# Attention loop of a transformer block: output projection ahead of the transposed sums, the router's count one step later, fewer instructions between linked router operations

## The edit

`project_out` of the unit before now stands ahead of `turn_sums` in step 3 of every unit. The router's count, with what VectorE does on its result (`assign`, `slots`), moves from step 0 to step 1 of unit 6. `link` no longer puts a semaphore instruction of VectorE behind its wait, except at two places in `order`; `stand_alone` is `eng.sem_inc(s.s_passed, 1)`, and nothing waits for `s_passed`.

```diff
--- before.py
+++ after.py
@@ -458,9 +458,10 @@
         self.ch = Chain(dve, self.S["chain"])
         self.ch.enter(0, g, self.LINKS)
 
-    def link(self, ins):
+    def link(self, ins, alone=False):
         self.ch.link(ins)
-        stand_alone(self.ch.eng, self.s)
+        if alone:
+            stand_alone(self.ch.eng, self.s)
 
     def statistics(self, dve, g):
         nc, tmp, stats = self.nc, self.tmp, self.stats
@@ -530,10 +531,10 @@
         self.link(nc.vector.tensor_reduce(red[:, 1, :], self.ex[:, :, :], AX_X, ALU.add))
         self.link(nc.vector.reciprocal(red[:, 2, :], red[:, 1, :]))
         self.link(nc.vector.tensor_tensor(self.pr[:, :, :], self.ex[:, :, :],
-                                          red[:, 2, :].unsqueeze(2).to_broadcast(wide), ALU.mult))
+                                          red[:, 2, :].unsqueeze(2).to_broadcast(wide), ALU.mult), alone=True)
         for t in range(SB_TILES):
             ins = nc.vector.max(self.top[:, t, :], self.pr[:, t, :])
-        self.link(ins)
+        self.link(ins, alone=True)
 
     def choose(self, dve, g):
 
@@ -736,7 +737,7 @@
             u = CHUNKS * sb + c
             return u, u + 2, (c + 2) % CHUNKS, (sb if c + 2 < CHUNKS else sb + 1)
 
-        ROOT, TURN, LOGITS, EXPS, COUNT = (2, 2), (3, 2), (4, 0), (4, 1), (6, 0)
+        ROOT, TURN, LOGITS, EXPS, COUNT = (2, 2), (3, 2), (4, 0), (4, 1), (6, 1)
         few = ps[:, 0, 2 * P:2 * P + SB_TILES * EXPERTS]
 
         def whole(x):
@@ -874,8 +875,8 @@
                                 pe.wait_ge(S["xs"], START + vsb + 1)
                             project_v(v, vc)
                         if b == 3:
+                            project_out(u - 1, (c - 1) % CHUNKS, sb)
                             turn_sums(u)
-                            project_out(u - 1, (c - 1) % CHUNKS, sb)
                         values(c, b, u, G)
 
             turn(0, False)
```

## What the kernel has to compute

```python
def reference(...):
    x = L0_attn_a_hidden_states
    x = x + _L0_attn_a_ref(_layernorm(x, axis=-1), L0_attn_a_Wq, ...)   # window attention
    x = x + _L0_ffn_ref(_layernorm(x, axis=-1), L0_ffn_w_router, ...)   # experts
    x = x + _L0_attn_b_ref(_layernorm(x, axis=-1), L0_attn_b_W)         # full attention
    x = x + _L0_ffn_ref(_layernorm(x, axis=-1), L0_ffn_w_router, ...)
    return x
...
    # window attention, the part that the change touches
    q = _apply_rope(proj(Wq, bq))
    k = _apply_rope(proj(Wk, bk))
    v = proj(Wv, bv)
    scores = jnp.einsum('bhnqd,bhnkd->bhnqk', qb, kcat) * scale
    attn = jax.nn.softmax(scores, axis=-1)
    ctx = jnp.einsum('bhnqk,bhnkd->bhnqd', attn, vcat)
    return merged @ Wo.T + bo
...
    # router of the experts
    logits = xf @ w_router
    probs = jax.nn.softmax(logits, axis=-1)
    topk_w, topk_idx = jax.lax.top_k(probs, TOP_K)
```

## Baseline

| | before |
|---|---|
| median time of 3 runs, us | 1650.35 |
| lowest and highest, us | 1648.68, 1656.4 |
| the profiled execution's own time, us | 1654.07 |
| its span in the profile, us | 1652.3 |
| TensorE (PE) busy, of the span | 1296.9 us, 78% |
| VectorE (DVE) busy | 1046.4 us, 63% |
| ScalarE (ACT) busy | 915.1 us, 55% |
| GpSimd (POOL) busy | 782.1 us, 47% |
| mean granted TensorE clock | 0.897 of full speed |

### Profiler output for the unedited kernel

The page is one execution under the profiler, slowest core; times in us unless marked ns, Lnnn a source line. Parts: engine busy times, 40 slices in busy tenths (PEclk is TensorE's granted clock), DMA queues, the critical chain, the costliest instruction groups (busy, mean ns, idle before and its releaser), DMA issues. The chain is left out here.

```text
span 1652.3 us, 35398 instructions
## 1 busy us (share of the span) xinstructions
PE 1296.9 (78%) x9684; PEld 1011.8 (61%) x9684; DVE 1046.4 (63%) x3737; ACT 915.1 (55%) x2319; POOL 782.1 (47%) x808
## 2 busy tenths in 40 slices
PE   0699999999999899999981878916989944188891
PEld 0466666666666666666650878913775843187891
DVE  5666766767667677676764455555886877244563
ACT  1377767767667676767751444513866844044450
POOL 4356657666576756757662344510000007633451
PEclk9799999999999999999995888957999975588896
DMA  5799992000000000000003212140000001122115
GB/s 185 130 208 207 205 207 44 1 9 5 1 14 0 14 1 7 8 1 14 1 10 121 60 56 60 54 103 0 2 1 0 0 5 53 47 63 57 58 57 153
DMA packets 129385, 91.77 MB, mean 56 GB/s; under 512 B 9115, under 2 KB 122030, under 8 KB 128992
## 3 DMA queue, kind: packets, MB, share of 16 engines
q1 hardware_dynamic: 118848, 71.32, 20.3%
q0 software_dynamic: 9248, 16.94, 3.1%
q10 hardware_dynamic: 1152, 2.13, 0.4%
HBM read 30.86 MB, written 61.64 MB: 56 GB/s over the span
## 5 line engine op out<-in xcount | busy, mean ns | idle before, releaser
L969 DVE CUSTOM_DVE_ANT_0 sc<-ps,mask 128x256 f32<-128x256 f32 x518 | 198.5, 420 | 182.5 <-PE ps L784 172.5
L1119 POOL TENSOR_TENSOR rot<-rot,sin 128x512 f32<-128x512 f32 x132 | 179.6, 1360 | 234.8 <-DVE rot L978 234.8
L891 ACT ACTIVATE sc<-sc,mx 128x256 f32<-128x256 f32 x516 | 256.8, 501 | 22.1 <-DVE mx L969 13.2
L1264 POOL DMA_INDIRECT yt<-yo,xt x160 | 160.1, 1001 | 200.5 <-DVE yo L1364 172.5
L899 ACT COPY pT<-pt 128x512 f32<-128x512 f32 x257 | 150.3, 585 | 161.0 <-PE pt L794 151.6
L784 PE MATMUL ps<-K,Q 64*128 64x256 f32 x1036 | 189.7, 433 | 3.7 <-DVE mx L969 2.8
L422 POOL DMA_INDIRECT xg<-xw,slot x64 | 62.1, 970 | 243.1 <-DVE slot L284 225.4
L1324 ACT ACTIVATE hT<-ph,b 128x256 f32<-128x256 f32 x320 | 125.5, 475 | 88.9 <-PE ph L1287 88.9
L794 PE MATMUL pt<-ident,sc 128*128 128x128 f32 x1028 | 171.9, 291 | 0.0
L807 PE MATMUL po<-pT,V 128*64 128x128 f32 x2048 | 171.5, 289 | 0.0
L1305 PE MATMUL py<-w2s,hT 128*128 128x128 f32 x1280 | 161.3, 281 | 1.3 <-ACT hT L1324 1.2
(11 more groups left out here) (261 smaller groups left out, 2922.9 us busy)
## 6 DMA issues: line engine op xcount, KB each, us to landing
xg<-zeros SPq DMA_DIRECT2D x76, 520.0 KB, 9.9
xt<-xg SPq DMA_DIRECT2D x80, 130.0 KB, 2.1
got<-yt SPq DMA_DIRECT2D x32, 256.0 KB, 5.3
yt<-yo,xt POOLq DMA_INDIRECT x160, 2.3
x<-in_hidden SPq DMA_DIRECT2D x8, 256.0 KB, 8.3
w<-in_w SPq DMA_DIRECT2D x1, 2048.0 KB, 8.8
out_x<-x SPq DMA_DIRECT2D x8, 256.0 KB, 4.3
cos<-in_cos SPq DMA_DIRECT2D x1, 1024.0 KB, 7.3
```

What stands on the lines that cost most here:

```text
L891: nc.scalar.activation(sc[:, b, h, :], sc[:, b, h, :], ACT.Exp, scale=-1.0, bias=mx[:, b, h:h + 1], accum_out=ls[:, c % 2, b, h:h + 1]).th ...
L969: nc.vector.tensor_tensor_reduce(sc[:, b, h, :], ps[:, h, 0:2 * P], (mask0 if b == 0 else mask)[:, :], -float(HD) ** -0.5, 3e38, ALU.add, ...
L1119: nc.gpsimd.tensor_tensor(rot[:, which, :], rot[:, which, :], s.sin[:, pos(sb)], ALU.mult).then_inc(S["pool"], 1)
L1264: nc.gpsimd.indirect_dma_start(out=s.yt, out_offset=bass.IndirectOffsetOnAxis(ap=xt[:, k, r, HID:HID + 1].bitcast(U32), axis=0), in_=yo[:, ...
```

## On the chip

New time over old: 0.984, so faster.

The changed kernel takes 1626.47 us (median of 4 runs, 1625.06 to 1630.27) against 1653.38 us for the kernel before in the same comparison (1648.68 to 1658.37). The ratio is 0.984 with a 95% interval of 0.9803 to 0.9878: 27 us faster. The profiled executions have spans of 1652.3 and 1624.4 us, 27.9 us apart.

A forecast was written before the change was run, and what follows sets the result against it. TensorE was taken to set the attention loop's pace, so only removing its waits gains time: 27 + 10 + 2 = 39 us, less 1 us for late copies, 1650 - 38 = 1612 us, range 1601 to 1630.

The forecast's parts named there:

- 27 us for the wait that the output projection covers: Attention loop: projection put ahead covers the transposed sums' wait for GpSimd's spread sums; 27 of 29.7 us gained.
- 1 us for the later copies: Attention loop: sums reach `pj` about 1.06 us later, delaying the Q projection in few units; 1 us lost.
- 10 us for the count: Attention loop: count one step later avoids waiting for VectorE's last accumulation; 10 of 10.8 us in 7 groups gained.
- nothing for the links inside the loop: Attention loop: 19 dropped semaphore instructions per group cost VectorE little where it has slack; no gain counted.
- 2 us behind the loop only: Last group's router behind the loop: dropped semaphore instructions count there, where the wait is 6.0 us; 2 us gained.
- The prediction's strongest rival: Attention loop: denser TensorE's clock falls from 0.98 to 0.90, costing about 65 us, total 1677 us; slower overall given 0.03.
- the 36 predicted for it: Attention loop: 27 us for the covered wait plus 10 us for the count, less 1 us for late copies.

## Looking back

### Why the prediction was right, and where its sum was wrong

Predicted were 1612 us (1601 to 1630) and a gain of 38 us; measured were 1626.47 us and a gain of 27 us. The direction and the main cause were right; the prices of four steps were not: 27 us for the wait that the output projection covers, 1 us for the later copies, 10 us for the count and nothing for the links inside the loop.

**The main cause.** TensorE sets the pace in the attention loop (98.26 us busy of 105 before, 100.98 after), and its largest wait was that of the transposes of the inverted sums for GpSimd's spread sums: 29.7 us in 60 units. With the output projection in front, they are ready in time, and the wait is 0.4 us. With this move alone, and nothing else changed, the kernel took 1640.54 us against 1656.06 us, 15.5 us of gain, the wait fell from 29.7 to 5.2 us, and a group of the loop took 96.94 instead of 98.96 us. The shorter links alone gave about as much, 11 us of the kernel and 2.10 us a group (below); the two times are too close to rank the parts (ratios to the kernel before of 0.9871 to 0.9943 and 0.9899 to 0.9952).

**The term of 27 us for this wait was too high.** The wait went as predicted, 0.5 us in step 3 of an ordinary unit (3.64 to 3.14 us). What the prediction left out is that TensorE, once it no longer waits there, arrives earlier at places where another engine sets the time: with the move alone the wait at the count rose from 10.8 to 17.1 us and that for VectorE's maxima from 2.8 to 9.0 us, and 1 us a group went back at the start of each group (next paragraph). In place of 27 us the move gave 2.02 us a group, 14 us in seven groups, and some 4 us more in the first group.

**The term of 1 us for late copies was too small, and its place was another.** The prediction let the sums reach their buffer 1.06 us later and feared for the next Q projection, which waits for their copy, in few units. That projection has no such wait: the copy of the sums ended at 400.92 us (400.34 + 0.58) in the unit looked at, the Q projection started at 402.85 us. But the later copy makes ScalarE itself late. At the start of a group, and of several of its other units, it now ends 0.1 to 0.2 us behind the start of the next unit's first scores, where it ended 0.7 to 0.8 us ahead of it. In the middle of a group ScalarE goes on at once and nothing is lost. At the start of a group it stands idle for 2.07 to 2.40 us between this copy and its next exponentials, in the middle groups of every trace, before the change as well, and then TensorE waits for it. The start of a group before (ScalarE's copy, the scores, ScalarE's exponentials; TensorE doesn't wait):

```profile
466.31 0.58 ACT L921 COPY rT<-pj 128x512 f32<-128x512 f32 x1 [0.99 <-PE pj L815]
...
467.69 0.70 PE L784 MATMUL ps<-K,Q 64*128 64x256 f32 x4
...
469.30 0.51 ACT L891 ACTIVATE sc<-sc,mx 128x256 f32<-128x256 f32 x1 [2.40 <-DVE mx L969]
```

and after, with the waits of the transposes and of the K projection behind it:

```profile
450.16 0.58 ACT L922 COPY rT<-pj 128x512 f32<-128x512 f32 x1 [0.74 <-PE pj L816]
...
450.64 0.70 PE L785 MATMUL ps<-K,Q 64*128 64x256 f32 x4
...
452.91 0.51 ACT L892 ACTIVATE sc<-sc,mx 128x256 f32<-128x256 f32 x1 [2.17 <-DVE mx L970]
...
454.06 0.66 PE L795 MATMUL pt<-ident,sc 128*128 128x128 f32 x4 [0.20 <-ACT sc L892]
...
455.11 0.50 PE L755 MATMUL pj<-xh,wkh 128*128 x1 [0.40 <-ACT lin L906]
```

The first two steps of a group take 5.90 us instead of 5.02 us, and 6.06 us with the projection's move alone: 0.9 to 1.0 us a group, where the sum had 1 us in all. The profile puts ScalarE's pause down to VectorE's maxima, but the maxima that these exponentials need were finished before the copy. The loop over the groups turns in this place; that the turn is the pause is read from the program and not shown by a run.

**The term of 10 us for the count was wrong.** The prediction took the wait at the count (10.8 us) as removed by one step of delay. It turned into others: 5.0 us at the count, now for VectorE's maxima, and a rise from 2.8 to 15.8 us for the scores' wait on the maxima. The five steps from the last accumulation to behind the slots took 19.33 us before and 19.32 us after. The move alone gave 3 us (1653.06 against 1656.06 us), and its absence beside the other two parts cost 0.4 to 0.7 us a group, 3 to 5 us in seven. The cause is GpSimd. In their new place VectorE's slot operations fall under the rotation of Q: the first product took 1.26 us (0.18 before) and the cast 1.05 us (0.17 before), and the maxima that TensorE waits for stand behind them. The timeline of the changed kernel, where the first product ends with the first GpSimd operation and the cast with the second:

```profile
431.39 1.38 POOL L1120 TENSOR_TENSOR rot<-rot,sin 128x512 f32<-128x512 f32 x1 [5.06 <-DVE rot L979]
...
431.57 1.25 DVE L578 TENSOR_TENSOR r_picked<-r_hot,r_place 128x32 f32<-128x32 f32 x1
...
432.98 1.26 POOL L1127 TENSOR_TENSOR Q<-lin,rot 128x512 f32<-128x512 f32 x1 [0.20 <-POOL rot L1120]
433.22 1.05 DVE L581 CAST r_slot<-r_slotf 128x8 uint32<-128x8 f32 x1
...
434.73 1.04 PE L785 MATMUL ps<-K,Q 64*128 64x256 f32 x4 [1.48 <-DVE mx L970]
```

With GpSimd's rotation cut to 16 columns and VectorE's program unchanged, the product took 0.21 us and the cast 0.17 us, and a group 93.54 instead of 95.54 us: 2 us a group were lost to this meeting, as much as the projection's move won, and this includes what the half-clock stretch behind the wait cost (below), which the middle groups then no longer have. By the Trainium skill's page "SBUF — State Buffer", section "SBUF: two separate sides", VectorE and GpSimd share one port pair as an exclusive lock: a GpSimd operation and a VectorE operation that is in a two-port mode, or has two SBUF inputs while GpSimd's reads SBUF, exclude each other, and whichever starts second blocks until the first is done. The traces agree for the product, which has two SBUF inputs, with 1.26 against 0.21 us; the cast has one, and no run shows in which mode it ran. Moving the slots out of the rotation, to unit 7, made them short (0.18 us) and yet cost 1.66 us a group, because GpSimd's scatter waits for them (2.5 us a group) and TensorE then for GpSimd, 3.3 us a group.

**The links were sized at nothing in the loop, which was wrong.** The prediction gave them 2 us behind the loop only, where the stretch from the last projection to the last count fell from 24.0 to 22.6 us, 1.4 us. Alone they took 11 us off the kernel (1644.97 against 1656.06 us) and 2.10 us off a group. About 0.3 us of this is a shorter wait at the count, 0.45 us go with maxima that come earlier behind four linked operations (a linked operation starts 0.21 us behind its forerunner instead of 0.32 us), and 1.5 us is one step that ran at half of TensorE's clock before and at full clock without the 19 instructions. By whole groups the clock's share is smaller: in the kernel before a group without such a stretch took 98.1 us, those with one 98.9 to 99.0 us. With the whole change the half-clock stretch is there again in five of the seven groups, two steps later, behind the 1.48 us wait of the scores. Its window:

```profile
436.00:439.40 3.40, 3.40 (x20) 3.07 (x20) 2.37 (x6) 1.10 (x4) 2.54 (x3) 0.52 0.01 2
```

So what the clock gives with the shorter links alone was lost again. That isn't the count's new place alone: with the projection moved, the links shortened and the count at its old place TensorE waited 2.1 us at the count, and the stretch stood behind or in that wait in six of the seven groups. The three parts do not add up: alone they take 2.02, 0.84 and 2.10 us off a group, 4.96 us in all, and together 3.42 us.

**The clock.** The prediction's strongest rival feared a fall from 0.98 to 0.90 in a denser loop. It stayed at 0.98. (By the rival's own figures the fall would have cost 800 × 0.98 / 0.90 − 800 = 71 us and not 65.) But 5.5 us were given back in the full attention behind it, where no instruction changed and the granted clock was 0.95 instead of 0.97; no term stood for this. TensorE ran 23.1 us of the stage at half clock instead of 10.7 us, and half of the 12.4 us between them, 6.2 us, is about the time lost (an estimate from these two figures). The other six traces have 208.8 to 214.1 us in this stage with the same instructions, and the longer ones have more of it at half clock (10.8 us in the shortest, 23.0 us in the longest). What decides it no run shows.

The loop gave 30.7 us of the 36 predicted for it, the router behind it 1.4 of 2, and the later stages took 4.2 us back (-1.0 + 5.5 - 0.3) where nothing was expected: 30.7 + 1.4 - 4.2 = 27.9 us, the difference of the spans. That the time fell inside the range of 1601 to 1630 us is in part luck: the terms for the covered wait and for the count were some 9 and 7 us too high by the runs of each part alone, and the links, which gave 11 us alone where the sum had 2, made up for some 9 us of that.

**Open.** No run leaves out the projection's move or the links alone from the whole change, and the whole change was not run on the chip of the parts. How the gain divides among them when all are in place is thus known only by comparing groups of the traces step by step, not by a run. In the loops of both kernels the half-clock stretches came behind the wait of 1.55 us at the count (before) and of 1.48 us of the scores (after), but not behind every such wait (one of seven before and two of seven after have none), and no run isolated what sets them off.

### What to carry to other kernels

When a wait of the pacing engine is removed, look at what it reaches next: price the gain by the next engine that will be late, step by step, not by the sum of the wait. Look at the other work of the engine that is made late, and at the places where it has a pause of its own: a copy 0.9 us later cost nothing inside a group and 0.9 us at each group's start. Before moving short VectorE operations by a step, look at what GpSimd runs in the new place: operations of 0.18 us became operations of 1.26 us. And a moved operation has readers on other engines as well; the slots in a free place of VectorE were late for GpSimd.

### What the runs showed of the hardware

Short VectorE operations on SBUF ended together with GpSimd's tensor operation beside them (from 0.18 to 1.26 us for a product, and from 0.17 to 1.05 us for a cast of 8 elements a partition). The maxima, which read PSUM, took 0.42 us whether GpSimd worked beside them or not. A semaphore instruction of VectorE between two linked operations cost 0.11 us (0.32 us from start to start with it, 0.21 us without). ScalarE stood idle for 2.07 to 2.40 us at the place where the loop over the groups turns. Stretches of 3.4 us at half of TensorE's clock (the granted clock of the one shown is 0.52, close to the 1.2 GHz level of the two) stood in six of the seven groups with a router before and in five after, each time at the place of that group's longest wait of TensorE; in the five steps around the count one cost 1.5 us (4.01 against 2.51 us for one step). By whole groups, from one count to the next, it was less: those with such a stretch took 95.5 to 95.6 us in the changed kernel, those without 94.8 us.
